# Store waits moved from the end of two stages to their readers, and spread landmark keys made one stage earlier

## The diff under test

The semaphores of the stores of q, k, v and of x1 are made outside their stages, so that they live on. `neighbourhood_qkv` no longer waits for its stores before it ends: in the next stage SyncE, GpSimd, VectorE and ScalarE wait for them as their first instructions, TensorE does not. `neighbourhood_attention` no longer waits for the stores of x1: SyncE does so at the start of `nystrom_qkv`, ahead of the loads of x1. There the token sums move from `kl_z` to `z_t`, and their pooled sums from `z_t` to `xn`; GpSimd clears `kl_z` at the start of the stage; the landmark products and copies run in the order keys, then queries; and VectorE copies k_l into `kl_z` at the end of the stage. The clearing, the copies and TensorE's wait for them leave `landmarks_and_pinv`.

```diff
@@ -334,9 +334,8 @@
...
         qk_mm, hi_out, lo_out, v_mm, v_out = sem("qk_mm"), sem("hi_out"), sem("lo_out"), sem("v_mm"), sem("v_out")
-        qk_stored = [sem("qk_stored0"), sem("qk_stored1")]
-        v_stored = [sem("v_stored0"), sem("v_stored1")]
-        zero_ready, pad_stored = sem("zero_ready"), sem("pad_stored")
+        qk_stored, v_stored, pad_stored = k.qk_stored, k.v_stored, k.pad_stored
+        zero_ready = sem("zero_ready")
         NM = 2 * CH
@@ -402,10 +401,6 @@
...
                             load_window_part(k, sp, 0, 0, part, k.qk_landed[0])
-                sp.wait_ge(pad_stored, 96)
-                for s in range(2):
-                    sp.wait_ge(qk_stored[s], 64 * (NG // 2))
-                    sp.wait_ge(v_stored[s], 16 * (NG // 2))

@@ -525,7 +520,7 @@
...
         vx_landed = [sem(f"vx_landed{c}") for c in range(TC)]
-        x1_stored = [sem(f"x1_stored{c}") for c in range(TC)]
+        x1_stored = k.x1_stored
         qk_landed, high_landed = k.qk_landed, k.high_landed
@@ -577,6 +572,9 @@
...
             def _(sp):
+                for s in range(2):
+                    sp.wait_ge(k.qk_stored[s], 64 * (NG // 2))
+                    sp.wait_ge(k.v_stored[s], 16 * (NG // 2))
                 def load_qk(i, s):
@@ -597,6 +595,10 @@
...
             def _(pool):
+                for s in range(2):
+                    pool.wait_ge(k.qk_stored[s], 64 * (NG // 2))
+                    pool.wait_ge(k.v_stored[s], 16 * (NG // 2))
+
                 def store(i, c):
@@ -625,8 +627,6 @@
...
                 store(TR - 1, TC - 1)
-                for c in range(TC):
-                    pool.wait_ge(x1_stored[c], 16 * TR)

@@ -709,6 +709,10 @@
...
             def _(dve):
+                for s in range(2):
+                    dve.wait_ge(k.qk_stored[s], 64 * (NG // 2))
+                    dve.wait_ge(k.v_stored[s], 16 * (NG // 2))
+
                 def max_of(i, c, p):
@@ -767,6 +771,10 @@
...
             def _(act):
+                for s in range(2):
+                    act.wait_ge(k.qk_stored[s], 64 * (NG // 2))
+                    act.wait_ge(k.v_stored[s], 16 * (NG // 2))
+
                 def exp(i, c, p):
@@ -806,11 +814,11 @@
...

-        x_sums = k.kl_z[:, :, 1:, :].rearrange("p (j b) h m -> p j b (h m)", j=CH)
-        pooled = k.z_t[:, 0:CH, 1:3, :]
+        x_sums = k.z_t[:, :, 1:, :].rearrange("p (j b) h m -> p j b (h m)", j=CH)
         t_in = sb("t_in", [P, 2, GT, D])
...
         xn = sb("xn", [P, GT, D])
+        pooled = xn[:, 0:CH, :].rearrange("p j (b m) -> p j b m", b=B)
         xt_hi, xt_lo = sb("xt_hi", [P, 2, CH, GRP], F32R), sb("xt_lo", [P, 2, CH, GRP], F32R)
@@ -827,13 +835,17 @@
...
         w_again_ready, pooled_ready, lm_mm = sem("w_again_ready"), sem("pooled_ready"), sem("lm_mm")
+        kl_clear, k_l_out = sem("kl_clear"), sem("k_l_out")
         t_view = k.x1.rearrange("(g t p) d -> g p t d", t=GT, p=P)
         NW = 3 * D // P
+        LM_ORDER = (2, 3, 0, 1)
         V_BANK = 6
...
             def _(sp):
+                for c in range(TC):
+                    sp.wait_ge(k.x1_stored[c], 16 * TR)
                 for g in range(NG):
@@ -942,9 +954,15 @@
...
                 values_out(NG - 1)
+                dve.wait_ge(kl_clear, 1)
+                dve.wait_ge(k_l_out, 1)
+                for h in range(HC):
+                    p0 = DH * h
+                    last = nc.vector.tensor_copy(k.kl_z[p0:p0 + DH, :, h, :], k.k_l[p0:p0 + DH, :, :])

...
             def _(pool):
+                nc.gpsimd.memset(k.kl_z[:, :, :, :], 0.0).then_inc(kl_clear, 1)
                 for g in range(NG):
@@ -1013,7 +1031,7 @@
...
                 pe.wait_ge(pooled_ready, 1)
-                for m in range(2 * CH):
+                for m in LM_ORDER:
                     pe.wait_ge(qk_out, 2 * CH * (NG - 1) + m + 1)
@@ -1063,12 +1081,14 @@
...
                 copies(NG - 1)
-                for m in range(2 * CH):
-                    act.wait_ge(lm_mm, m + 1)
+                for i, m in enumerate(LM_ORDER):
+                    act.wait_ge(lm_mm, i + 1)
                     to = k.q_l if m < CH else k.k_l
                     for b in range(B):
-                        nc.scalar.activation(to[:, b * CH + m % CH, :], banks[:, CH + m, b * LM:(b + 1) * LM], ACT.Identity,
+                        last = nc.scalar.activation(to[:, b * CH + m % CH, :], banks[:, CH + m, b * LM:(b + 1) * LM], ACT.Identity,
                                              bias=b_qk[:, m:m + 1], scale=(QK_SCALE if m < CH else 1.0) / LT)
+                    if i == CH - 1:
+                        last.then_inc(k_l_out, 1)

@@ -1113,7 +1133,7 @@
...
         k_lo, ql_lo = k.k1.bitcast(F32R), k.q_l[:, :, :].bitcast(F32R)
-        dve_step, cleared, k_l_ready, ones_ready = sem("dve_step"), sem("cleared"), sem("k_l_ready"), sem("ones_ready")
+        dve_step, ones_ready = sem("dve_step"), sem("ones_ready")
         scores_done, shifted, exped, a_ready = sem("scores_done"), sem("shifted"), sem("exped"), sem("a_ready")
@@ -1151,7 +1171,6 @@
...
                 nc.gpsimd.memset(ones[:, :], 1.0).then_inc(ones_ready, 1)
-                nc.gpsimd.memset(k.kl_z[:, :, :, :], 0.0).then_inc(cleared, 1)
                 nc.gpsimd.memset(k.w_lm[:, :, DH:], 1.0)
@@ -1188,12 +1207,6 @@
...
                     nc.vector.tensor_scalar(eyes[:, e, :], k.ident[:, :], c, None, ALU.mult)
-
-                dve.wait_ge(cleared, 1)
-                for h in range(HC):
-                    p0 = DH * h
-                    last = nc.vector.tensor_copy(k.kl_z[p0:p0 + DH, :, h, :], k.k_l[p0:p0 + DH, :, :])
-                last.then_inc(k_l_ready, 1)

@@ -1252,7 +1265,6 @@
...
             def _(pe):
-                pe.wait_ge(k_l_ready, 1)
                 for n in range(NGR):
@@ -2270,6 +2282,7 @@
...
         k.w1_landed = ctx.enter_context(nc.semaphore("w1_landed"))
+        k.x1_stored = [ctx.enter_context(nc.semaphore(f"x1_stored{c}")) for c in range(TC)]
         k.banks = ctx.enter_context(nc.psum_tensor("banks", [P, 8, 512], F32))
@@ -2321,6 +2334,9 @@
...
                 k.bad_set = first_layer.enter_context(nc.semaphore("bad_set"))
+                k.pad_stored = first_layer.enter_context(nc.semaphore("pad_stored"))
+                k.qk_stored = [first_layer.enter_context(nc.semaphore(f"qk_stored{s}")) for s in range(2)]
+                k.v_stored = [first_layer.enter_context(nc.semaphore(f"v_stored{s}")) for s in range(2)]
                 load_and_group_stats(k)
```

## What the kernel has to compute

```python
x = x + L0_conv(_gn(x))                # neighbourhood attention, 7x7 window, 8 heads of 32
t = _to_tokens(x)                      # 2 x 2304 tokens of 256
t = t + L1_attn(_ln_t(t), ...)         # Nystrom attention, below
t = t + L1_ffn(_ln_t(t), ...)          # 8 experts, 2 chosen per image

def L1_attn(x, ...):
    xn = layernorm(x) * gamma + beta
    q, k, v = split(xn @ w_qkv.T)                      # to heads, q scaled
    l = n // M                                         # M = 128 landmarks
    q_l = q.reshape(b, HEADS, M, l, DH).mean(3)
    k_l = k.reshape(b, HEADS, M, l, DH).mean(3)
    attn1 = softmax(q @ k_l^T);  attn2 = softmax(q_l @ k_l^T);  attn3 = softmax(q_l @ k^T)
    out = attn1 @ _moore_penrose_pinv(attn2) @ (attn3 @ v)   # six iterations
    ...                                                # + convolution of v, @ w_out.T + b_out
    return x + out
```

## The kernel as it stood

| | us |
|---|---|
| median of 3 runs | 1485.5 (1478.65 to 1486.24) |
| the profiled execution's own time | 1483.27 |
| its span in the profile | 1481.7 |
| TensorE busy | 1336.4 (90%) |
| VectorE busy | 993.2 (67%) |
| ScalarE busy | 726.7 (49%) |
| GpSimd busy | 369.2 (25%) |
| mean granted TensorE clock | 0.948 of full |

### Its profile

How to read it: one execution, slowest core, us unless ns; L and a number is a source line. 1 busy time by engine, 2 the same in 40 slices (tenths; PEclk the granted TensorE clock), 3 DMA queues, 4 the chain that set the end, 5 groups by cost and what they waited for, 6 DMA issues and landing times. The chain is left out here.

```text
span 1481.7 us, 31695 instructions
## 1 busy us (share of the span) xinstructions
PE 1336.4 (90%) x10314; PEld 1201.1 (81%) x10314; DVE 993.2 (67%) x2274; ACT 726.7 (49%) x1956; POOL 369.2 (25%) x523
## 2 busy tenths in 40 slices
PE   3987989998799769989999899997599999999998
PEld 3986767776689659976668799995599999999998
DVE  5554988999699664457741588885466666566654
ACT  4454877887555325556531466662333333333332
POOL 2000222222121165002200455552112223123110
PEclk7897999999889879999999999998799999999999
DMA  7998787787211046024600000000400100200000
GB/s 220 280 344 273 239 251 249 259 272 255 64 54 54 11 163 188 8 69 112 164 7 0 5 0 1 2 0 1 115 1 0 57 23 21 79 1 0 12 22 32
DMA packets 100546, 144.84 MB, mean 98 GB/s; under 512 B 15194, under 2 KB 86170, under 8 KB 98914
## 3 DMA queue, kind: packets, MB, share of 16 engines
q1 hardware_dynamic: 88546, 105.64, 22.2%
q0 software_dynamic: 11904, 37.97, 9.2%
HBM read 97.71 MB, written 44.48 MB: 96 GB/s over the span
## 5 line engine op out<-in xcount | busy, mean ns | idle before, releaser
L2188 ACT ACTIVATE moe_hid<-banks,moe_b 128x384 f32<-128x384 f32 x192 | 111.6, 582 | 268.5 <-PE banks L121 268.5
L2229 DVE CAST moe_hid_hi<-moe_hid 128x384 fp32r<-128x384 f32 x192 | 104.7, 545 | 150.6 <-ACT moe_hid L2188 149.0
L778 ACT ACTIVATE na_probs<-banks,na_neg_max 96x252 f32<-96x252 f32 x384 | 174.5, 461 | 46.9 <-DVE na_neg_max L715 40.5
L715 DVE TENSOR_REDUCE na_neg_max<-banks 96x2 f32<-96x504 f32 x192 | 125.7, 670 | 25.1 <-PE banks L642 25.1
L119 PE MATMUL banks<-moe_y_hi,moe_w_hi 128*128 128x384 f32 x384 | 132.0, 344 | 10.9 <-DVE moe_w_lo L2253 10.4
L2231 DVE TENSOR_TENSOR moe_hid_lo<-moe_hid,moe_hid_hi 128x384 fp32r<-128x384 f32 x192 | 130.9, 682 | 6.7
L119 PE MATMUL banks<-moe_hid_hi,moe_w_hi 128*128 128x384 f32 x384 | 130.2, 339 | 0.0
L120 PE MATMUL banks<-moe_y_lo,moe_w_hi 128*128 128x384 f32 x384 | 129.8, 338 | 0.0
L121 PE MATMUL banks<-moe_y_hi,moe_w_lo 128*128 128x384 f32 x384 | 129.7, 338 | 0.0
L121 PE MATMUL banks<-moe_hid_hi,moe_w_lo 128*128 128x384 f32 x384 | 129.3, 337 | 0.0
L120 PE MATMUL banks<-moe_hid_lo,moe_w_hi 128*128 128x384 f32 x384 | 129.2, 336 | 0.0
(11 more groups left out here) (300 smaller groups left out, 3358.5 us busy)
## 6 DMA issues: line engine op xcount, KB each, us to landing
na_k<-k_parts SPq DMA_DIRECT2D x24, 672.0 KB, 7.9
k_w<-k_parts POOLq DMA_DIRECT2D x48, 288.0 KB, 6.9
na_v_w<-v_pad SPq DMA_DIRECT2D x96, 126.0 KB
q_parts<-qkv_qk SPq DMA_DIRECT2D x24, 384.0 KB, 3.6
k_parts<-qkv_qk SPq DMA_DIRECT2D x24, 384.0 KB, 4.1
na_q<-q_parts SPq DMA_DIRECT2D x24, 384.0 KB, 6.7
moe_raw_w<-in_w SPq DMA_DIRECT2D x8, 1024.0 KB
na_k<-k_parts POOLq DMA_DIRECT2D x12, 672.0 KB, 6.4
```

The lines of the kernel that those rows point to most:

```text
L715: nc.vector.tensor_reduce(neg_max[:, c, 2 * p:2 * p + 2], banks[0:QT, S_BANK + p, 0:2 * KEYS].rearrange("p (e m) -> p e m", e=2), axis=AX. ...
L778: nc.scalar.activation(probs[:, p % 2, e, :], banks[0:QT, S_BANK + p, e * KEYS:(e + 1) * KEYS], ACT.Exp, bias=neg_max[:, c, h:h + 1], accu ...
L2188: nc.scalar.activation(hid[:, m % RAW, :], banks[:, H_BANK + m % 2, 0:GRP], ACT.Gelu, bias=b1[:, n, m:m + 1]).then_inc(h_act, 1)
L2229: nc.vector.tensor_copy(hid_hi[:, m % RING, :], hid[:, m % RAW, :]).then_inc(hid_hi_ready, 1)
```

## Timing with the edit

The kernel needs nearly the same time, 0.49% less.

In nine executions each the changed kernel took 1476.04 us (median; 1471.68 to 1479.65) and the kernel before 1486.15 us (1478.65 to 1487.96). The ratio is 0.9951 with a 95% interval of 0.9930 to 0.9971, so some 7.3 us less (4.3 to 10.4). This ratio is not the quotient of the two medians, which lie 10.1 us apart; this document goes by the ratio and its interval. The profiled execution has a span of 1469.9 us, against 1481.7 before; those 11.8 us are one pair of executions, and part of them lies where the change does not reach.

A forecast was written before the change was run, and what follows sets the result against it. No engine was taken as the limit, but the stretches between stages where every engine stands still: 1.0 + 0.6 + 3.9 + 0.8 = 6.3 us less, from a span of 1481.7 us; predicted 1479.2 us, range 1474 to 1484.5.

The forecast's parts named there:

- two of its four terms: Starts of neighbourhood attention and of second projections: 1.0 and 0.6 us gained from the engines' end-of-stage meeting and first product.
- the landmark part: Second projections to landmark scores: scores start 3.9 us earlier and run 0.8 us faster, 4.7 us together.
- Scores start 3.9 us earlier, as VectorE's spread copies run beside ScalarE's: Second projections to landmark scores: keys' landmarks first, VectorE's four copies beside ScalarE's last two pairs, scores near 504.2 us.
- The scores run faster after a shorter pause: Eight landmark score products, 6.17 us after 5.17 idle: may gain 0.8 us, since VectorE's reductions soon pace them.
- About 1 us at the start of the attention: Projections to attention: TensorE some 3 us earlier, others still wait for stores; about 1 us gained (0.4 to 1.3).
- About 0.6 us at the start of the second projections: Attention to second projections: token load still needs the stores, so only the engines' meeting is saved, about 0.6 us.
- The weight transposes move up by more than 3 us: Start of second projections: weight transposes and copies can move up by more than 3 us; the token load can't.

## Afterwards

### Why the total came out right, and which steps did not

The forecast was 1479.2 us, from a sum of 6.3 us less; measured were 1476.04 us and a ratio of 0.9951 (0.9930 to 0.9971), some 7.3 us less. The total held, in part by luck: two of its four terms, 1.6 us together, did not show in the time, another was twice its size, and the landmark part, forecast at 4.7 us, was worth 7.1 us (4.0 to 10.1) by itself, of which the trace shows 5.68.

**The main cause** is the stretch from the landmarks to the pseudo-inverse: the clearing and filling of `kl_z`, the spread keys, no longer stand between the landmarks and the scores. With the landmark part alone (keys first, clearing and spread copies one stage earlier) the kernel took 1477.08 us against 1483.64 (ratio 0.9952), as much as the whole change gives; with the store waits alone moved it took 1481.92 (ratio 0.9998, 0.9976 to 1.0020). In the traces, first landmark product to first transpose of the softmax went from 18.46 to 12.78 us, 5.68 less, and the runs that had the landmark part in full all showed 12.78 or 12.79.

**Scores start 3.9 us earlier, as VectorE's spread copies run beside ScalarE's: held.** It was 4.10 (8.78 to 4.68 us after the first landmark product). The reading behind it held too: ScalarE's two pairs of query copies (0.62 us a copy) cover VectorE's four copies (1.72) but for the last 0.1 us. With the queries made first instead, the scores started 6.41 us after it.

**The scores run faster after a shorter pause: right mechanism, mis-sized.** This term of the sum was 0.8 us and measured 1.6 (9.68 to 8.10 us from the first score product to the first transpose). In the kernel before TensorE had idled for 5.2 us, and the granted clock then stood at 0.50 of full, 1.2 GHz, over the first 3 us of the scores. With products nobody reads in that pause, and nothing else changed, the clock stayed at 1.00 and the scores took 3.60 us instead of 6.17. In the changed kernel the pause is 1.06 us and the scores take 3.67 us at a clock of 1.00. The Trainium skill, "TensorE: Matmul & The Clock Gate", in "Part 1: The HAM clock gate", has the array at 1.2 GHz by default and after idling and at 2.4 GHz once warm; the trace agrees, with 0.50 of full after the 5.2 us of idling and 1.00 where they were filled. The forecast took only 0.8 us because VectorE's reductions would pace the scores; but at half clock the first reduction had to wait 2.12 us for its scores (510.18 after 508.06) and at full clock 1.13 (497.49 after 496.36), and the ones after it were held up too (the fourth came 6.69 us after the scores began, and 5.11).

**About 1 us at the start of the attention: the start moved, the time did not.** TensorE began its first score products 1.44 us after the issue of the last store instead of 4.69, as forecast, and VectorE's first reduction came after 4.25 us instead of 5.43, which is the gain of about 1 us. The step that failed is that this is on the path. The data of that store landed 4.0 us after its issue, so the value loads of the first tiles moved by only 0.4 us (4.51 to 4.11), and the products with the values wait for these loads and the loads of x behind them: the first of them waited 4.53 us, where it had waited 3.61. It came 13.76 to 14.50 us after the store's issue in five traces with moved waits and 13.61 to 14.29 in three without, so what VectorE had gained was gone there. The first stored tile came 23.23 to 24.77 us after the issue in those five, and 23.52, 23.58 and 25.12 in the three: no gain that can be told from the scatter.

**About 0.6 us at the start of the second projections: the load moved, a gain is not shown.** The token load did move by 0.87 us. From the last addition of the attention to the landmark products it is 104.62, 105.86 and 106.12 us with the waits at the end, and 104.74, 104.89 and 105.00 in three kernels with moved waits. The means are 0.66 apart, about the forecast 0.6, but the scatter is 1.5, so this term is neither shown nor refuted. In two of those three the bias products (single-column products of the weights, early in the stage) ran at half clock (3.57 us instead of 2.14) and the first tokens were no earlier than before (17.54 and 17.56 us after the last store, against 17.45). In the changed kernel they were 0.89 us earlier, and the projections behind them took back 1.02, with the granted clock at half for longer: 0.50 of full in the stretch from 16 to 20 us after the token load, where it had been 0.79.

**The weight transposes move up by more than 3 us: wrong, by 2 us.** They moved by 1.0 (4.43 to 3.43 us after the last store's issue). It was taken for granted that the meeting of all engines at the end of a stage ends as soon as nobody waits for the stores. But GpSimd had issued the last store itself, and its drain at the end of the stage lasted 3.16 us behind it; with SyncE issuing the last four stores, the transposes began 1.90 us after the last addition instead of 4.14. The drain also held the token load, which the forecast had put down to the landing of the stores: the last store landed 2.4 us after its issue and the load began at 3.53; with SyncE's stores it began at 2.66. The Trainium skill, "Perfetto Trace Analysis", in "DMA Instruction — SWDGE (GPSIMD)", says that the profiler ends such an instruction when its descriptors are written and not when the data has moved; the trace agrees: 0.58 us are shown for this store, and its data landed 2.4 us after the issue.

**What was not the change.** The profiled executions differ by 11.8 us, more than the 7.3 us of the ratio and the 10.1 between the medians. The attention was 4.13 us shorter in the trace after; over eight traces it ran from 258.36 to 262.49 us, with 259.46, 259.66 and 262.49 where the waits stood at the end and 258.36, 259.74, 259.90, 261.29 and 261.94 where they were moved. Another 2.41 us lie ahead of any changed instruction: the last store of the first projections was issued at 124.33 to 126.74 us in the eight traces, the two ends being the kernel after and the kernel before. Read from one pair of traces, both would have gone to the credit of the store waits.

### What to carry to other kernels

At a seam between stages, look for small work that sits between the last product of one stage and the first of the next (a clearing, a spreading copy), do it earlier in a buffer that is free, and make first what that work needs. Besides its own length such a seam can cost what a half clock costs after it: here 1.6 of 5.7 us. Moving a store wait into the next stage bought nothing that could be measured here, where the next stage's first loads read those stores. An engine that issued the stores itself may still hold the meeting, as GpSimd did. Test each part alone: in one pair of traces of this kernel a stage of 260 us differed by 4 us, more than the moved waits were forecast to gain.

### What the runs showed of the hardware

In four kernels the attention's last work was a store issued by GpSimd, for which nothing in that stage waited by a semaphore. TensorE began the next stage 3.43 to 3.47 us after that issue, though the data had landed after 2.4: GpSimd's drain at the end of the stage lasted 3.16 to 3.20 us, against 1.45 us where the store had landed before it. With the last store on SyncE's queue TensorE began the next stage 1.43 to 1.45 us after the issue. Sixteen bias products with a single column took 1.95 us at a granted clock of 1.00 and 3.57 us at 0.50. At the seam before the scores a TensorE pause of 5.2 us left the clock at 0.50 for the first 3 us behind it; one of 2.8 us let it fall within the next products (5.37 us for eight), and one of 1.06 us kept it full (3.67 us for eight).
